# Half products ahead of the last transposes, and reset sums behind a partial sum, in a recurrent graph network on one core

## The edit

Three things move; no arithmetic is added or left out. At the first half of the second step (`n` = 0, `x` = 0), the first halves of M1, M6 and M5 are issued ahead of the wait for the state's second half, and then come all four transposes L11, L22, L12, L21 and the second halves; ScalarE takes L12 ahead of its copy of M1 there. In the new-state gate of the halves that end a step, L11's transposes are issued behind M4 instead of ahead of it. In the update gate (`j` = 1), VectorE issues the four reset sums behind `u3` and the sum that follows it, instead of ahead of the bias pair of tile 0.

```diff
--- before.py
+++ after.py
@@ -534,19 +534,31 @@
                 if x == 0 and p == 0:
 
                     h_banks = [bank[6], bank[7], bank[4], bank[5]] if n == 0 else half_banks(g - 1)
-                    if n == 0:
-                        pe.wait_ge(state_ready, 8)
-                    else:
-                        pe.wait_ge(node_ready, 4 * (n - 1) + 2)
-                    if n == 0:
-                        leaf(1, "L11", h_banks[0])
-                    leaf(1, "L22", h_banks[3])
+                    first = 7 * leaves
                     if n == 0:
                         pe.wait_ge(leaf_act, 3)
-                        pe.wait_ge(leaf_sum, 2)
-                    else:
-                        pe.wait_ge(value_ready, 12 * (n - 1) + 8)
-                    first = 7 * leaves
+                        pe.wait_ge(leaf_sum, 4)
+                        pe.wait_ge(leaf_lo, first + 7)
+                        pe.wait_ge(leaf_hi, first + 7)
+                        product(n, x, M1, a, 0, BT)
+                        product(n, x, M6, b, 0, BT)
+                        product(n, x, M5, c, 0, BT)
+                        pe.wait_ge(state_ready, 8)
+                        for e, op in enumerate(("L11", "L22", "L12", "L21")):
+                            leaf(1, op, h_banks[(0, 3, 2, 1)[e]])
+                        pe.wait_ge(leaf_lo, first + 8)
+                        product(n, x, M1, a, BT, HALF)
+                        second_uses(M2)
+                        pe.wait_ge(leaf_lo, first + 10)
+                        product(n, x, M2, a, 0, HALF)
+                        for i, op in enumerate((M6, M5, M7, M3, M4)):
+                            second_uses(op)
+                            pe.wait_ge(leaf_lo, first + 11 + i if op != M4 else first + 9)
+                            product(n, x, op, where[op], BT if op in (M6, M5) else 0, HALF)
+                        return
+                    pe.wait_ge(node_ready, 4 * (n - 1) + 2)
+                    leaf(1, "L22", h_banks[3])
+                    pe.wait_ge(value_ready, 12 * (n - 1) + 8)
                     pe.wait_ge(leaf_lo, first + 7)
                     pe.wait_ge(leaf_hi, first + 7)
                     product(n, x, M1, a, 0, BT)
@@ -636,11 +648,11 @@
                 part(M7, b)
                 pe.wait_ge(part_act, 2 * done + 2)
                 part(M3, c)
+                pe.wait_ge(part_dve, PARTS * done + AT_U3)
+                part(M4, b)
                 if j == 2 and p == 1 and not last_step:
                     pe.wait_ge(node_ready, 4 * n + 1)
                     leaf(1, "L11", a)
-                pe.wait_ge(part_dve, PARTS * done + AT_U3)
-                part(M4, b)
 
             pe.wait_ge(agg_act, NB)
             pe.wait_ge(agg_dve, NB)
@@ -861,13 +873,14 @@
                     i = 2 * (n // 2) + 1
                     if n == 0:
                         banks = {"L11": bank[6], "L22": bank[5], "L12": bank[4]}
-                        leaf_first(i, ("L11", "L22"), banks)
+                        leaf_first(i, ("L11", "L22", "L12"), banks)
                     else:
                         h = half_banks(g - 1)
                         banks = {"L22": h[3], "L12": h[2]}
                         leaf_first(i, ("L22",), banks)
                     take("m1")
-                    leaf_first(i, ("L12",), banks)
+                    if n > 0:
+                        leaf_first(i, ("L12",), banks)
                     leaf_sums(i)
                     take("c11")
                     take("m5")
@@ -1323,8 +1336,6 @@
                 step(add_bias(buf[:, 3, :], m1, 1, n1))
                 dve.wait_ge(part_act, 2 * done + 2)
                 step(add_bias(buf[:, 2, :], buf[:, 2, :], 1, n2))
-                if j == 1:
-                    reset_sums(n)
                 ready(4)
                 add_bias(buf[:, 0, :], a[:, :], 0, n1).then_inc(value_ready, 1)
                 if fresh_here:
@@ -1335,6 +1346,8 @@
                 assert parts[0] == PARTS * done + AT_U3 == PARTS * (done + 1)
                 own_wait()
                 v.tensor_tensor(buf[:, 2, :], u3, buf[:, 2, :], ALU.add).then_inc(value_ready, 1)
+                if j == 1:
+                    reset_sums(n)
                 if fresh_here:
                     leaf_sums(n + 1, half_banks(g - 1)[3])
                 if j == 2:
```

## What the kernel has to compute

```python
def gated_graph_network(state, A, ...):          # state: 2048 x 256, A: 2048 x 2048 of 0 and 1
    for _ in range(5):
        s_in, s_out = state @ in_W.T + in_b, state @ out_W.T + out_b
        a_in, a_out = A @ s_in, A.T @ s_out
        a = concatenate([a_in, a_out, state])
        r = sigmoid(a @ r_W.T + r_b)             # reset gate
        z = sigmoid(a @ z_W.T + z_b)             # update gate
        h_hat = tanh(concatenate([a_in, a_out, r * state]) @ h_W.T + h_b)
        state = (1 - z) * state + z * h_hat
    return tanh(state @ o1_W.T + o1_b) @ o2_W.T + o2_b

h = relu(layernorm(x))
x = x + dense_graph_layer(h, adj)                # mean over neighbours, two dense layers, relu
h = relu(layernorm(x))
x = x + gated_graph_network(h, adj, ...)
```

## The kernel as it stood

| | |
|---|---|
| median of 3 runs | 1275.48 us (1275.31 to 1275.56) |
| the profiled execution | 1275.44 us, span 1273.6 us, mean granted TensorE clock 0.993 |
| TensorE (PE) busy | 1244.5 us, 98% |
| VectorE (DVE) busy | 724.5 us, 57% |
| ScalarE (ACT) busy | 278.8 us, 22% |

### One profiled run, no edit

How to read it: one execution, slowest core, us unless ns; L and a number is a source line. 1 busy time by engine, 2 the same in 40 slices (tenths; PEclk the granted TensorE clock), 3 DMA queues, 4 the chain that set the end, 5 groups by cost and what they waited for, 6 DMA issues and landing times.

```text
span 1273.6 us, 12854 instructions
## 1 busy us (share of the span) xinstructions
PE 1244.5 (98%) x4922; PEld 603.5 (47%) x4922; DVE 724.5 (57%) x1222; ACT 278.8 (22%) x544; POOL 3.0 (0%) x9
## 2 busy tenths in 40 slices
PE   7999999999998999999999999999999999999998
PEld 5666654444443444444444444444444444444445
DVE  5577654065647458258547538745744863672674
ACT  4756211010013012022302103211211330120121
POOL 0000000000000000000000000000000000000000
PEclk9899999999998999999999999999999999999999
DMA  8454093015292820840380281075066019106201
GB/s 302 138 172 156 34 346 140 1 41 223 115 347 108 330 99 1 289 173 0 145 318 0 101 301 61 1 279 184 0 217 245 1 56 350 56 33 232 87 1 66
DMA packets 44410, 182.97 MB, mean 144 GB/s; under 512 B 3521, under 2 KB 13506, under 8 KB 28610
## 3 DMA queue, kind: packets, MB, share of 16 engines
q1 hardware_dynamic: 43344, 178.40, 38.4%
q0 software_dynamic: 720, 3.67, 0.8%
q10 hardware_dynamic: 290, 0.14, 0.1%
HBM read 147.07 MB, written 35.13 MB: 143 GB/s over the span
## 4 chain that ended last, share of the span: by engine, by line
PE 83%; DVE 6%; issue 1%; ACT 0%; DVEq 0%
PE bank L308 81%; DVE GZ L1308 1%; PE bank L471 1%; DVE GZ L1311 1%; DVE u_buf L1334 1%; DVE RT L1246 0%; DVE RT L1248 0%; DVE GZ L1321 0%; DVE GR L1244 0%; DVE RT L1249 0%; DVE ST L1284 0%; DVE GH L1281 0%; PE bank L424 0%; DVE work L1190 0%; DVE ST L1192 0%
## 5 line engine op out<-in xcount | busy, mean ns | idle before, releaser
L308 PE MATMUL bank<-slot,LF 128*128 128x512 f16 x1792 | 391.0, 380 | 0.0
L308 PEld LDWEIGHTS bank<-slot,LF 128*128 128x128 f16 x1792 | 175.8, 98 | 211.4 <-issue 4.5
L308 PE MATMUL bank<-X,W 128*128 128x512 f32 x384 | 180.5, 592 | 0.0
L308 PE MATMUL bank<-XT,W 128*128 128x512 f32 x288 | 136.2, 595 | 5.2 <-DVE u_buf L1334 5.2
L308 PEld LDWEIGHTS bank<-X,W 128*128 128x128 f32 x384 | 72.5, 190 | 88.0 <-issue 86.9
L308 PE MATMUL bank<-work,WG 128*128 128x512 f32 x224 | 97.1, 592 | 0.0
L308 PE MATMUL bank<-AT,SN 128*128 (+1 forms) x256 | 97.0, 379 | 0.0
L308 PE MATMUL bank<-A,SN 128*128 (+1 forms) x256 | 97.0, 379 | 0.0
L308 PEld LDWEIGHTS bank<-XT,W 128*128 128x128 f32 x288 | 53.8, 190 | 75.5 <-issue 62.9
L1211 DVE TENSOR_TENSOR u_buf<-bank,m_buf 128x512 f32<-128x512 f32 x16 | 11.1, 691 | 130.7 <-PE bank L308 130.7
L726 ACT ACTIVATE m_buf<-bank 128x512 f32<-128x512 f32 x40 | 23.8, 596 | 235.4 <-PE bank L308 235.4
(11 more groups left out here) (170 smaller groups left out, 1368.3 us busy)
## 6 DMA issues: line engine op xcount, KB each, us to landing
slot<-quad_d SPq DMA_DIRECT2D x112, 1024.0 KB, 5.5
WG<-in_adj SPq DMA_DIRECT2D x32, 512.0 KB, 4.3
quad_d<-AT SPq DMA_DIRECT2D x14, 1024.0 KB, 5.0
quad_d<-A SPq DMA_DIRECT2D x14, 1024.0 KB, 6.3
SN<-in_x SPq DMA_DIRECT2D x2, 1024.0 KB, 10.5
x_d<-SN POOLq DMA_DIRECT2D x4, 512.0 KB, 2.9
x1o<-x_d SPq DMA_DIRECT2D x1, 2048.0 KB, 8.3
out<-res SPq DMA_DIRECT2D x4, 512.0 KB, 3.0
```

The lines of the kernel that those rows point to most:

```text
L308: return pe.matmul(o, l, r, start=start, stop=stop, skip_group_check=again)
```

## A guess before measuring

The prediction took TensorE, busy 98% of the span, to bound the kernel, so only its waits could be won. Gains of 6.0 + 5.2 + 0.3 = 11.5 us gave 1264.0 us, range 1261.5 to 1267.5.

## Measured

Faster: a run takes 1.1% less time than it did.

The changed kernel takes 1261.28 us (median of 5 runs, 1259.78 to 1261.46) against 1275.5 us before: 14.2 us less, ratio 0.9888 with a 95% interval of 0.9876 to 0.9899. The profiled execution took 1261.28 us.

What follows compares the result with a forecast made beforehand.

Steps and rivals of the forecast that it cites:

- the idle stretch: Between first and second step: TensorE's 5.7 us standstill and 2.5 us of low clock behind it go; net gain 6.0 us.
- the third and smallest term: New-state gate: L11's transposes behind M4 remove the 0.8 us wait for the renewed tile; net gain 0.3 us.
- the update gate's term: M4 waits 0.66 us for u3, eight times; with the reset sums moved, all 5.2 us go.
- The order of work in the update gate: u3 is done before M3 ends; the four reset sums end some 1.0 us too early to hold up the next gate.
- The way in which the forecast could have come out slower: Moved reset sums delay the new-state gate's first product by 2.7 us, eight times (21.3 us): 1285.3 us; chance of slower 0.01.
- 2.0 us and 0.2 us for latencies: Between the steps, new waits: 0.6 us state, about 0.4 us L11, about 1.0 us copy of M1; some 0.2 us latencies.

## Review

### Why the direction and the mechanisms were right and the time was not

The forecast was 1264.0 us with a range of 1261.5 to 1267.5; the kernel took 1261.28 us. The gain was 14.2 us where 11.5 us had been summed, so the forecast missed 2.7 us, a fifth of a gain whose sources it had right. The main cause of the outcome is that two kinds of waits of TensorE went away: the eight waits of the update gate's M4 for the partial sum `u3`, worth 7.4 us (with the reset sums moved alone the kernel took 1267.99 us against 1275.89), and the idle stretch between the first and the second step with the low clock behind it, worth 6.05 us (with the half products moved alone, 1269.39 us). Of what was missed, 2.2 us lie in the first of these, 0.7 us in the third and smallest term (L11's transposes), and next to nothing in the idle stretch; 0.2 us go off again, since in the changed kernel's execution the first step ended that much later.

**The step that failed is the size of the update gate's term: 5.2 us were summed, 7.4 us came.** The forecast took the 0.66 us of idle time that the profile lists for each wait as its cost. The cost is 0.92 us, as the trace shows by starts. These rows are the changed kernel's update gate:

```profile
580.91 0.69 DVE L1345 TENSOR_TENSOR u_buf<-bank,m_buf 128x512 f32<-128x512 f32 x1
...
582.25 0.68 DVE L1257 TENSOR_TENSOR GR<-GR 128x512 f32<-128x512 f32 x1
...
582.43 1.02 PE L308 MATMUL bank<-ST,W 128*128 128x512 f32 x2
...
583.28 1.88 PE L308 MATMUL bank<-XT,W 128*128 128x512 f32 x4
...
584.30 0.68 DVE L1262 TENSOR_TENSOR RT<-GR,RT 128x512 f32<-128x512 f32 x1
...
585.00 1.02 PE L308 MATMUL bank<-XS,W 128*128 128x512 f32 x2
...
585.86 1.88 PE L308 MATMUL bank<-X,W 128*128 128x512 f32 x4
```

M4's last pair of float32 matmuls starts at 585.00 us, 1.72 us behind its first four, and the next gate's first product at 585.86 us, 0.86 us behind the pair, although the pair's own record lasts 1.02 us: the records of successive matmuls overlap by 0.16 us. M3's pair and M4 stand 0.85 us apart in the same way (582.43 and 583.28 us). In the kernel before, M3's last pair and the last pair of M4 were

```profile
589.16 1.02 PE L308 MATMUL bank<-ST,W 128*128 128x512 f32 x2
...
592.66 1.02 PE L308 MATMUL bank<-XS,W 128*128 128x512 f32 x2
```

and M4 started between them at 590.84 us. At the pace of the changed kernel it would have started at 590.02 us; it came 0.82 us late, of which the list shows 0.66, since it counts from the modelled end of the pair at 590.18 us. It then took 1.82 us to its last pair instead of 1.72. So 0.16 us of lost overlap, 0.66 us listed and 0.10 us of restart make 0.92 us, and eight times that is 7.4 us. An experiment bore this out: with only the last of the four reset sums moved behind `u3` (1269.85 us), the list of TensorE's waits had no row for `u3` left, and each gate still lost 0.32 us. That the restart's 0.10 us is the load of M4's first weights, which did not run ahead of the wait, is a reading of the row of weight loads, which begin only with M4, at 590.84 us; no run took it apart further.

The Trainium skill, "Perfetto Trace Analysis", section "Tensor Engine Instruction (MATMUL, LD_WEIGHTS)", says that the profile estimates a matmul's end from the instruction's size and a delay of SBUF, and does not observe it. The trace agrees, with records of 1.02 us whose successors start 0.86 us behind their start. The Trainium skill, "TensorE: Matmul & The Clock Gate", section "Step-by-step: what each phase is for", says that the drain of one matmul overlaps the fill of the next, and that weight loads are pulled ahead of running matmuls where the row groups don't conflict or the load goes to the background buffer. That fits the 0.16 and the 0.10 us that a wait costs here beyond its listed idle time; no run here shows that these are the causes.

**The order of work in the update gate was right.** The forecast had `u3` done before M3 ends, and the four reset sums done some 1.0 us before M4 ends and the next gate begins. In the rows above `u3` starts at 580.91 us, 2.4 us ahead of M4; the reset sums run from 582.25 to 584.98 us, and the next gate starts at 585.86 us, 0.9 us behind them. The way in which the forecast could have come out slower, the sums standing in the way of the new-state gate with all their 2.7 us, had that much slack to use up first.

**Between the steps the size was right, 6.0 us against 6.05, and so was the mechanism.** The granted clock of 0.51 behind the idle stretch, the 1.2 GHz level, did hang on the idle time: with the stretch filled by matmuls whose results were overwritten (1272.98 us against 1275.89), the clock stayed at 1.00 and 2.5 us came back by the trace, as summed. The new waits list 1.84 us (0.56 for the state, 0.59 for L11, 0.69 for the copy of M1), where 2.0 us and 0.2 us for latencies had been set. 5.7 + 2.5 - 1.84 would be 6.4 us, 0.3 us more than came. The traces settle where that went: filling the stretch gave 2.5 us, so moving real work into it gave the other 3.55. The 24 matmuls take 5.18 us at the full clock (5.34 us of record less 0.16 of overlap), so the two waits that the filled kernel doesn't have, for L11 and for the copy of M1, cost 1.63 us where 1.28 are listed, some 0.17 us more each. In part the 6.0 was luck: the wait for L11 was set too low (0.4 us, 0.59 listed) and that for the copy of M1 too high (1.0 us, 0.69 listed).

**The transposes of L11 behind M4 gave 1.0 us where 0.3 had been set.** The forecast took the listed 0.8 us of three waits for the renewed state as the gain, and as the price 0.2 us at each of the three places, since VectorE's split of L11 now comes ahead of the sum behind M4 and of the next renewals of the state (0.8 less 0.6 is 0.2, not the 0.3 that it entered). The price is there, a little smaller, and the gain is larger, for the same reason as in the update gate. The changed kernel behind L11's transposes:

```profile
604.76 3.62 PE L308 MATMUL bank<-slot,LF 128*128 128x512 f16 x16
...
606.38 1.49 PEld L308 LDWEIGHTS bank<-slot,LF 128*128 128x128 f16 x8 [0.23 <-DVE LF L1148]
...
608.31 0.42 PEld L471 LDWEIGHTS bank<-cst,ST 128*128 128x128 f32 x4 [0.43 <-DVE ST L1297]
608.32 0.66 PE L471 MATMUL bank<-cst,ST 128*128 128x128 f32 x4
```

VectorE splits L11 from 605.64 us, adds the sum behind M4 only then, from 606.25 us, and has the renewed state that L12's transposes need at 608.26 us. The load for these transposes waits 0.43 us for it. From the first product's start to the transposes it takes 3.56 us, against 3.46 us before, and the four transposes, of which the first is slow behind the wait, take 0.49 us to the next matmul instead of 0.44. That is a price of 0.16 us for each place. The wait of 0.23 us in the row at 606.38 us, for the split itself, costs nothing: the 16 matmuls last 3.62 us in both kernels.

On the other side, the listed 0.26 us of the old wait again understate it. The kernel before had

```profile
608.11 1.02 PE L308 MATMUL bank<-GR,W 128*128 128x512 f32 x2
609.39 0.66 PE L471 MATMUL bank<-cst,ST 128*128 128x128 f32 x4 [0.26 <-DVE ST L1284]
```

and from this pair, M3's last, to the first product it took 4.79 us before (608.11 to 612.90 us) and 4.31 us after (600.45 to 604.76 us), 0.48 us less. Less the price that is 0.32 us (by the copies of M1 it is 0.34), and three times that is 1.0 us. This part was not run alone. The figure is that of the starts in the traces of the kernels before and after; with the reset sums moved alone, and with the half products moved alone, nothing moved at these three places by more than 0.01 us.

### What to carry to other kernels

Size a wait of TensorE by starts: take the time from the last matmul ahead of the wait to some matmul well behind it, and subtract what the same sequence takes where nothing waits. The listed idle time was too small by 0.26 us at each of the eight waits of the update gate, between float32 matmuls of 512 columns, which matters where many short waits are removed. A wait can cost time without being listed, and a listed wait of a weight load can cost none. When a stall of several us ends a stage, look at the granted clock behind it as well: there the filled time and the clock are two terms, and work that needs nothing of the late input earns both.

### What was not expected of the hardware

With only the last of the four reset sums moved behind `u3`, M4's wait for `u3`, which ended together with the modelled end of the last matmul (588.68 and 588.69 us) and for which the list of TensorE's waits has no row, cost 0.32 us at each of eight places. The weight loads' row overstates the same wait, at 0.88 us. And 24 matmuls that compute nothing new, issued into the idle stretch between the first two steps, made the kernel 2.5 us faster by the trace: the granted clock behind it was 1.00 instead of 0.51.
